# The last two tiles of two attentions: tile 14 turned into its own scores' banks, and the last inverse sums ahead of the last copy

## The chip, the cores and the metric

The kernel runs on one core of a Trainium2 chip. Its time is the device time of one execution in microseconds. Engines are called PE (TensorE), DVE (VectorE), ACT (ScalarE), POOL (GpSimd) and SP (SyncE, which issues the loads). PSUM, where PE writes its results, has eight banks of 512 float32 per partition.

## What is computed

A small perceiver of depth 2 on two batches of 64 latent rows of width 256, with a context of 1024 rows for each batch. Six residual blocks follow one another, each on a layer norm of the running `x`:

```python
x = x + _L0_xattn_ref(ctx_1024, _layernorm(x), ...)   # cross attention, 16 heads of 64, 4 key heads, q and k rms-normed
x = x + _L0_attn_ref(_layernorm(x), ...)              # a scan and a small feed-forward
x = x + _L0_ffn_ref(_layernorm(x), ...)               # 8 experts, the best 2
x = x + _L1_xattn_ref(_layernorm(x), ctx_1024, ...)   # cross attention, 16 heads of 16
x = x + _L1_attn_ref(_layernorm(x), ...)              # self attention with a transformed score
x = x + _L1_ffn_ref(_layernorm(x), ...)               # a shared expert and 16 experts, the best 2
```

The change touches the two cross attentions, which both compute:

```python
scores = einsum(q, k)                  # 64 queries x 16 heads against 1024 keys, for each of 2 batches
attn = softmax(scores, axis=-1)
out = einsum(attn, v)
```

All of it is in float32.

## The kernel before

Each engine's program is written out by hand, in the order in which it runs; engines meet only at named semaphores. The cross attentions are called attention 0 and attention 1 (`l` is 0 or 1). Each goes through 16 tiles (`TILES`): a tile has 128 rows, which are two heads of one batch with 64 queries each, and all 1024 keys of that batch.

For tile `i` the steps are:

- `score(l, i)` on PE (L475 in attention 0, L494 in attention 1): two products of 128 x 512 into `scores(l, i)`, one of two pairs of PSUM banks that take turns (`wide_ps`; `bank_a` and `bank_b` are the one pair, `bank_c` and `bank_d` the other).
- `row_max` on DVE (L1028): the negated maximum of each row.
- `exp` on ACT (L826): exponentials into `prob` in SBUF, and each row's sum, which a second short instruction reads out of the accumulator.
- `p_turn` on PE (L515): 16 transposes of `prob`, the even ones into the bank `tr_ps[0]` and the odd ones into `tr_ps[1]`. These two banks serve all tiles, so each tile waits until both of the tile before have been copied out.
- `pt_even` on ACT (L836) and `pt_odd` on DVE (L1055): the copies of the two banks to `pt` in SBUF.
- `pv` on PE (L550, L557): the product with the values. Four tiles make a group `g`, whose product is issued in four parts, one beside each later tile.

The inverse of the row sums is made once for each group: `inv_sum` on DVE (L1037, L1039 or L1042) takes reciprocals into `acc`, `inv_spread` on PE (L538) turns and spreads them over the partitions into `inv_bank(g)`, `inv_read` on ACT copies them, and `pv_read` on DVE multiplies them with the product. For the last group `inv_bank` is the first half of `bank_c`:

```python
def inv_bank(g):
    return bank_c[:, 0:D] if g == 3 else pv_ps[g % 2][:, D:2 * D]
```

`attention(l)` exists on PE, ACT and DVE. Each is a loop over steps in which tile `i` is scored and tile `i - 2` turned. The last steps have no scores left: on PE come the transposes of tile 14, the third part of `pv` of group 2, the transposes of tile 15, the last part of `pv` of group 2, the spread of group 3 and all four parts of its `pv`. Behind attention 0 stands the output projection (L625), and then products for attention 1 that fill PE (L420, L403) while DVE does layer norms. Behind attention 1 stand its output projection (L714), the self attention and the 17 experts (L590, L769).

Of the kernel before, what the change touches and what calls it, by code (L numbers as in the profile page):

```python
# [27 lines left out]
B, T, D = 2, 64, 256  # L28
KT = D // P
S = 1024  # L30
NKEY = S // P
# [5 lines left out]
TILES = B * H0 // 2  # L37
# [41 lines left out]
def build(nc, t):  # L79

    with ExitStack() as ctx:
        known = {}

        def sem(name):

            if name not in known:
                known[name] = nc.alloc_semaphore(name=name)
            return known[name]
# [126 lines left out]
        def pt_half(i, x):  # L215

            at = (i % 2) * P + x * T
            return pt[:, (i // 2) % 4, :, at:at + T]

        def moe_bank(n):  # L220

# [139 lines left out]
        def _(pe):  # L361
# [142 lines left out]
            def p_turn(l, i):  # L504

                pe.wait_ge(sem(f"exp{l}"), i + 1)
                if i == 0:
                    pe.wait_ge(sem(("kn0", "v1")[l]), NCTX)
                else:
                    pe.wait_ge(sem(f"pt_even{l}"), i)  # L510
                    pe.wait_ge(sem(f"pt_odd{l}"), i)
                for kt in range(NKEY):
                    for x in range(2):
                        at = slice(64 * x, 64 * x + 64)
                        mm = pe.transpose(tr_ps[x][:, kt * T:(kt + 1) * T],  # L515
                                          prob[at, i % 3, kt * P:(kt + 1) * P], ident[at, at])
                        if kt == NKEY - 1:
                            mm.then_inc(sem(f"p_turn{l}"), 1)

            def inv_spread(l, g):  # L520

                pe.wait_ge(sem(f"inv_sum{l}"), g + 1)
                if g >= 2:
                    pe.wait_ge(sem(f"pv_read{l}"), g - 1)
                elif g == 0 and l == 0:
                    pe.wait_ge(sem("kT0"), NCTX // 2)
                    pe.wait_ge(sem("v0"), NCTX)
                elif g == 0:
                    pe.wait_ge(sem("kT1"), 8)
                for j in range(4):  # L530
                    if l == 0:
                        half = slice(D0 * (j // 2), D0 * (j // 2 + 1))
                        out = inv_bank(g)[half, (j % 2) * P:(j % 2 + 1) * P]
                        inv = acc[:, D0 * j:D0 * (j + 1)]
                    else:
                        out = inv_bank(g)[32 * j:32 * j + 32, 0:P]
                        inv = acc[:, 32 * j:32 * j + 32]
                    mm = pe.matmul(out, inv, ident, start=True, stop=True)  # L538
                mm.then_inc(sem(f"inv_spread{l}"), 1)
# [234 lines left out]
        def _(act):  # L774
# [54 lines left out]
            def pt_even(l, i):  # L829
# [3 lines left out]
                    act.wait_ge(sem("wkv_split1"), 2)  # L833
                if i >= 8 and i % 4 == 0:
                    act.wait_ge(sem(f"pv{l}"), i // 4 - 1)
                act.activation(pt_half(i, 0), tr_ps[0][:].rearrange("p (k q) -> p k q", k=NKEY),  # L836
                               ACT.Copy).then_inc(sem(f"pt_even{l}"), 1)

            def inv_read(l, g):
# [122 lines left out]
        def _(dve):  # L962
# [85 lines left out]
            def pt_odd(l, i):  # L1048
# [3 lines left out]
                    dve.wait_ge(sem("wkv_split1"), 2)  # L1052
                if i >= 8 and i % 4 == 0:
                    dve.wait_ge(sem(f"pv{l}"), i // 4 - 1)
                dve.tensor_copy(pt_half(i, 1), tr_ps[1][:].rearrange("p (k q) -> p k q", k=NKEY)  # L1055
                                ).then_inc(sem(f"pt_odd{l}"), 1)

            def pv_read(l, g):
# [14 lines left out]
            def attention(l):  # L1073
                for i in range(TILES + 7):
                    if i < TILES and (l == 1 or i >= 2):
                        row_max(l, i)
                    if l == 1 and i == 1:
                        dve.tensor_tensor(x_bias[:], xs[:], row("bo1"), ALU.add).then_inc(sem("x_bias0"), 1)
                    if 2 <= i < TILES + 2:
                        pt_odd(l, i - 2)  # L1080
                    if i >= 5 and i % 4 == 1 and i < TILES + 4:
                        inv_sum(l, (i - 5) // 4)
                    if i >= 10 and i % 4 == 2:
                        pv_read(l, (i - 10) // 4)
# [289 lines left out]
```

## Time and profile before

| | us |
|---|---|
| median of 3 runs | 214.85 |
| the three runs | 214.85, 214.1, 217.44 |
| the profiled execution | 214.25 |
| its span, from the first to the last instruction | 212.3 |
| PE busy in the span | 193.8 (91%) |
| DVE busy | 132.8 (63%) |
| ACT busy | 110.9 (52%) |
| POOL busy | 31.5 (15%) |

Busy shares are averages over stages with different limits. PE's busy time counts matmuls of which the ends are modelled, so a busy PE is not PE at its peak. All instants in the text are microseconds from the span's start in the one profiled execution.

### The profile page before, as it was taken

Reading aid. Unit: us, or ns where it says so; the run is one execution under the profiler, and the core shown is the slowest. Engines: PE = TensorE matmul, PEld = TensorE weight load, DVE = VectorE, ACT = ScalarE, POOL = GpSimd, SP = SyncE. Lnnn points to the kernel's source line nnn. Section 1 sums busy time; section 2 is a strip of 40 time slices with the busy share of each in tenths; the row PEclk is TensorE's granted clock in tenths of the full one; section 3 lists DMA queues with packets and bytes.
Section 4 is the critical chain, followed back from the end, with each engine's and each line's share of the span. In section 5 each row is a group of like instructions: output and inputs, shape, how many; then the busy total and the mean of one; then the engine's idle time right before and its main releaser. Section 6 shows DMA issues by size and latency. Waiting matters only on the chain.

```text
span 212.3 us, 4444 instructions
## 1 busy us (share of the span) xinstructions
PE 193.8 (91%) x1750; PEld 142.3 (67%) x1750; DVE 132.8 (63%) x291; ACT 110.9 (52%) x227; POOL 31.5 (15%) x39
## 2 busy tenths in 40 slices
PE   7699999889999999999999998999997875889993
PEld 6467878445565656889897984465665753679991
DVE  2466574589676763265355637988996354577774
ACT  2674757788676762044263476988786122022220
POOL 1239996700000000021000100000000010100000
PEclk9999999999999999999999999999999999999999
DMA  6999000000000000590000002992006400000000
GB/s 181 374 417 352 1 5 2 0 0 3 3 0 0 3 0 3 211 377 8 0 0 5 2 0 49 445 428 121 3 3 223 200 0 0 3 2 0 0 3 25
DMA packets 4035, 18.32 MB, mean 86 GB/s; under 512 B 808, under 2 KB 1712, under 8 KB 2992
## 3 DMA queue, kind: packets, MB, share of 16 engines
q1 hardware_dynamic: 4016, 18.05, 22.2%
q8 instruction: 14, 0.23, 0.5%
q14 instruction: 5, 0.04, 0.1%
HBM read 17.91 MB, written 0.13 MB: 85 GB/s over the span
## 4 chain that ended last, share of the span: by engine, by line
PE 74%; DVE 10%; issue 7%; ACT 5%; DMA 2%; POOLq 0%; POOL 0%; SPq 0%; DVEq 0%
PE bank L385 10%; PE bank L515 7%; PE wide L475 7%; PE bank L590 7%; PE bank L550 6%; PE wide L494 6%; PE bank L403 5%; PE bank L420 5%; PE wide L590 4%; DVE nmx L1028 3%; PE bank L769 3%; PE bank L557 3%; ACT prob L826 2%; DMA wkv_raw<-in_wkv 2%; DVE pt L1055 2%
## 5 line engine op out<-in xcount | busy, mean ns | idle before, releaser
L1028 DVE TENSOR_REDUCE nmx<-wide 128x1 f32<-128x1024 f32 x32 | 39.1, 1224 | 13.5 <-PE wide L475 7.9
L826 ACT ACTIVATE prob<-wide,nmx 128x1024 f32<-128x1024 f32 x32 | 35.6, 1114 | 5.4 <-DVE nmx L1028 4.8
L515 PEld LDWEIGHTS bank<-consts,prob 64*128 64x128 f32 x512 | 20.4, 138 | 22.4 <-issue 20.7
L836 ACT ACTIVATE pt<-bank 128x512 f32<-128x512 f32 x32 | 19.1, 597 | 13.2 <-PE bank L515 13.0
L515 PE MATMUL bank<-consts,prob 64*128 64x64 f32 x512 | 22.0, 225 | 3.5 <-DVE pt L1055 2.6
L319 POOL TENSOR_TENSOR sm<-sm,half 128x1 f32<-128x1 f32 x8 | 4.4, 552 | 138.9 <-DVE sm L975 133.4
L1055 DVE COPY pt<-bank 128x512 f32<-128x512 f32 x32 | 21.8, 683 | 3.8 <-PE bank L515 3.7
L475 PE MATMUL wide<-kT,qT 64*128 64x512 f32 x64 | 18.1, 641 | 1.4 <-ACT prob L826 0.8
L590 PEld LDWEIGHTS bank<-zT,wgu 128*128 128x128 f32 x136 | 17.5, 191 | 2.0 <-issue 1.4
L590 PE MATMUL bank<-zT,wgu 128*128 128x128 f32 x136 | 18.0, 276 | 0.8 <-DVE hid L1278 0.7
L494 PE MATMUL wide<-kT,qT 64*128 64x512 f32 x64 | 17.8, 636 | 0.3 <-ACT prob L826 0.2
L327 POOL TENSOR_TENSOR krs<-kss,half 128x4 f32<-128x4 f32 x16 | 16.0, 1010 | 7.9 <-DVE kss L1011 7.9
L550 PE MATMUL bank<-pt,vals 128*64 128x256 f32 x128 | 16.5, 386 | 0.0
L957 ACT ACTIVATE hid<-bank 128x128 f32<-128x128 f32 x17 | 4.7, 277 | 17.7 <-PE bank L590 17.7
L385 PE MATMUL bank<-wkv_hi,ctx_hi 128*128 128x512 f32 x32 | 11.2, 430 | 1.6 <-ACT ctx_hi L865 1.6
L797 ACT ACTIVATE kT<-bank,cols 128x512 f32<-128x512 f32 x8 | 5.5, 688 | 12.5 <-PE bank L403 12.5
L806 ACT ACTIVATE vals<-bank 128x256 f32<-128x256 f32 x16 | 6.1, 384 | 11.1 <-PE bank L420 11.1
L769 PE MATMUL bank<-wdn,hid 128*128 128x256 f32 x34 | 10.1, 384 | 0.7 <-DVE acc L1291 0.7
L550 PEld LDWEIGHTS bank<-pt,vals 128*64 128x64 f32 x128 | 8.4, 136 | 3.2
L385 PE MATMUL bank<-wkv_lo,ctx_hi 128*128 128x512 f32 x32 | 10.1, 395 | 0.1
L1020 DVE TENSOR_TENSOR kn<-bank,krs 128x256 f32<-128x256 f32 x16 | 6.7, 420 | 5.3 <-POOL krs L327 5.3
L385 PE MATMUL bank<-wkv_hi,ctx_lo 128*128 128x512 f32 x32 | 10.0, 395 | 0.0
(195 smaller groups left out, 334.8 us busy)
## 6 DMA issues: line engine op xcount, KB each, us to landing
wgu<-in_wgu SPq DMA_DIRECT2D x1, 2304.0 KB, 15.8
wdn<-in_wdn SPq DMA_DIRECT2D x1, 2176.0 KB, 8.6
w<-in_w SPq DMA_DIRECT2D x2, 1024.0 KB, 8.1
wgu<-in_wgu SPq DMA_DIRECT2D x1, 2048.0 KB, 10.8
ctx_raw<-in_ctxT SPq DMA_DIRECT2D x3, 512.0 KB, 8.4
wq<-in_wq SPq DMA_DIRECT2D x1, 1024.0 KB, 7.6
wo<-in_wo SPq DMA_DIRECT2D x1, 1024.0 KB, 12.5
watt<-in_watt SPq DMA_DIRECT2D x1, 1024.0 KB, 4.7
```

The costliest lines, as they stand in the source:

```text
L327: pool.tensor_tensor(krs[:, i % 2], kss[:, i % 2], half[:, 0:4], ALU.pow).then_inc(sem("krs"), 1)
L385: mm = pe.matmul(kv_bank(i)[:], a[:, k, sl], w[:, k, :], start=(n == 0 and k == 0), stop=(n == 2 and k == KT - 1))
L475: mm = pe.matmul(scores(0, i)[:, c * 512:(c + 1) * 512], qT0[at:at + 64, b, 2 * r:2 * r + 2, :], kT0[at:at + 64, pair, b * S + c * 512:b * ...
L494: mm = pe.matmul(scores(1, i)[:, c * 512:(c + 1) * 512], qT1[at:at + 64, b, KT * c + ft, 2 * (j % 2):2 * (j % 2) + 2], kT1[at:at + 64, ft, ...
L515: mm = pe.transpose(tr_ps[x][:, kt * T:(kt + 1) * T], prob[at, i % 3, kt * P:(kt + 1) * P], ident[at, at])
L550: mm = pe.matmul(pv_ps[g % 2][64 * j:64 * j + 64, 0:256], v[:, (2 * hf + j) * D0:(2 * hf + j + 1) * D0], pt[:, (2 * g + j) % 4, kt, :], st ...
L590: mm = pe.matmul(out, lhs(k), rhs(k), start=(k == 0), stop=(k == n - 1))
L769: pe.matmul(banks[2 + m % 2][:, 0:D], hid[:, m % 2, 1, :], wdn[:, m, :], start=True, stop=True).then_inc(sem("exp_dn"), 1)
L826: act.activation(prob[:, i % 3], scores(l, i)[:], ACT.Exp, bias=nmx[:, l, i:i + 1], accum_out=sums[:, l, i:i + 1]).then_inc(sem(f"exp{l}"), 1)
L836: act.activation(pt_half(i, 0), tr_ps[0][:].rearrange("p (k q) -> p k q", k=NKEY), ACT.Copy).then_inc(sem(f"pt_even{l}"), 1)
L1028: dve.tensor_reduce(nmx[:, l, i:i + 1], scores(l, i)[:], AX.X, ALU.max, negate=True).then_inc(sem(f"nmx{l}"), 1)
L1055: dve.tensor_copy(pt_half(i, 1), tr_ps[1][:].rearrange("p (k q) -> p k q", k=NKEY)).then_inc(sem(f"pt_odd{l}"), 1)
```

## The change

In both attentions, tile 14's transposes write into the two banks that held tile 14's scores, `turned_bank(l, 14, x)`, and no longer into `tr_ps`. They wait for exponential 14 only. Tile 15's transposes write into `tr_ps` as before, and wait for the copies of tile 13. The copies of tile 14 read from the new place. The spread of group 3 in attention 0 writes into `bank_c`, one of the banks which there hold the turned tile 14, so it waits for both copies of tile 14 as well. On DVE `inv_sum(l, 3)` moves from behind the copy of tile 15 to ahead of it.

```diff
+        def turned_bank(l, i, x):
+
+            return scores(l, i)[:, x * 512:(x + 1) * 512] if i == TILES - 2 else tr_ps[x][:]
...
                 pe.wait_ge(sem(f"exp{l}"), i + 1)
                 if i == 0:
                     pe.wait_ge(sem(("kn0", "v1")[l]), NCTX)
-                else:
-                    pe.wait_ge(sem(f"pt_even{l}"), i)
-                    pe.wait_ge(sem(f"pt_odd{l}"), i)
+                elif i != TILES - 2:
+                    pe.wait_ge(sem(f"pt_even{l}"), min(i, TILES - 2))
+                    pe.wait_ge(sem(f"pt_odd{l}"), min(i, TILES - 2))
                 for kt in range(NKEY):
                     for x in range(2):
                         at = slice(64 * x, 64 * x + 64)
-                        mm = pe.transpose(tr_ps[x][:, kt * T:(kt + 1) * T],
+                        mm = pe.transpose(turned_bank(l, i, x)[:, kt * T:(kt + 1) * T],
                                           prob[at, i % 3, kt * P:(kt + 1) * P], ident[at, at])
...
                 if g >= 2:
                     pe.wait_ge(sem(f"pv_read{l}"), g - 1)
+                    if g == 3 and l == 0:
+                        pe.wait_ge(sem("pt_even0"), TILES - 1)
+                        pe.wait_ge(sem("pt_odd0"), TILES - 1)
...
-                act.activation(pt_half(i, 0), tr_ps[0][:].rearrange("p (k q) -> p k q", k=NKEY),
+                act.activation(pt_half(i, 0), turned_bank(l, i, 0).rearrange("p (k q) -> p k q", k=NKEY),
                                ACT.Copy).then_inc(sem(f"pt_even{l}"), 1)
...
-                dve.tensor_copy(pt_half(i, 1), tr_ps[1][:].rearrange("p (k q) -> p k q", k=NKEY)
+                dve.tensor_copy(pt_half(i, 1), turned_bank(l, i, 1).rearrange("p (k q) -> p k q", k=NKEY)
                                 ).then_inc(sem(f"pt_odd{l}"), 1)
...
+                    if i == TILES + 1:
+                        inv_sum(l, 3)
                     if 2 <= i < TILES + 2:
                         pt_odd(l, i - 2)
-                    if i >= 5 and i % 4 == 1 and i < TILES + 4:
+                    if i >= 5 and i % 4 == 1 and i < TILES:
                         inv_sum(l, (i - 5) // 4)
```

DVE's instructions at the end of attention 0 before the change: the row maximum of tile 15 (`nmx`), the copies of tiles 13, 14 and 15 (`pt`), the reciprocals and their spread to `acc`, and the two reads of `pv` products (`oT`).

```order
81 L1028 TENSOR_REDUCE nmx<-wide 128x1 [waits score0]
82 L1055 COPY pt<-bank 128x8x64 [waits p_turn0] x3
83 L1037 RECIPROCAL rsum<-sums 128x4 [waits inv_spread0,exp0]
84 L1039 COPY acc<-rsum 128x256 [waits dve_link]
85 L1063 TENSOR_TENSOR oT<-bank,x_96 128x4x64 [waits pv0,inv_all] x2
```

The same place on DVE after the change; line numbers are higher by seven.

```order
81 L1035 TENSOR_REDUCE nmx<-wide 128x1 [waits score0]
82 L1062 COPY pt<-bank 128x8x64 [waits p_turn0]
83 L1062 COPY pt<-wide 128x8x64 [waits p_turn0]
84 L1044 RECIPROCAL rsum<-sums 128x4 [waits inv_spread0,exp0]
85 L1046 COPY acc<-rsum 128x256 [waits dve_link]
86 L1062 COPY pt<-bank 128x8x64 [waits p_turn0]
87 L1070 TENSOR_TENSOR oT<-bank,x_96 128x4x64 [waits pv0,inv_all] x2
```

The copy of tile 14 now reads a `wide` bank, and the reciprocals and `acc` stand between it and the copy of tile 15.

PE's instructions at the end of attention 0 before the change, from the transposes of tile 14 (`prob`) to the spread (`acc`):

```order
186 L515 MATMUL bank<-consts,prob 128x64 [waits pt_odd0,pt_even0,exp0]
187 L515 MATMUL bank<-consts,prob 128x64 x15
188 L550 MATMUL bank<-pt,vals 64x256 [waits pt_odd0,pt_even0]
189 L550 MATMUL bank<-pt,vals 64x256 x3
190 L515 MATMUL bank<-consts,prob 128x64 [waits pt_odd0,pt_even0,exp0]
191 L515 MATMUL bank<-consts,prob 128x64 x15
192 L550 MATMUL bank<-pt,vals 64x256 [waits pt_odd0,pt_even0]
193 L550 MATMUL bank<-pt,vals 64x256 x3
194 L538 MATMUL wide<-consts,acc 64x128 [waits pv_read0,inv_sum0]
```

The same place on PE after the change:

```order
186 L519 MATMUL wide<-consts,prob 128x64 [waits exp0]
187 L519 MATMUL wide<-consts,prob 128x64 x15
188 L557 MATMUL bank<-pt,vals 64x256 [waits pt_odd0,pt_even0]
189 L557 MATMUL bank<-pt,vals 64x256 x3
190 L519 MATMUL bank<-consts,prob 128x64 [waits pt_odd0,pt_even0,exp0]
191 L519 MATMUL bank<-consts,prob 128x64 x15
192 L557 MATMUL bank<-pt,vals 64x256 [waits pt_odd0,pt_even0]
193 L557 MATMUL bank<-pt,vals 64x256 x3
194 L545 MATMUL wide<-consts,acc 64x128 [waits pt_even0,pt_odd0,pv_read0,inv_sum0]
```

No matmul changes its place; two waits leave tile 14's transposes and two come to the spread. In attention 1 the order changes in the same way, except that the spread gets no new wait.

## Rows read from the trace of the kernel before

**Rows 1.** The summary page: granted TensorE clock in 40 slices, and the ending chain.

```profile
PEclk9999999999999999999999999999999999999999
...
PE 74%; DVE 10%; issue 7%; ACT 5%; DMA 2%; POOLq 0%; POOL 0%; SPq 0%; DVEq 0%
```

**Rows 2.** Timeline, end of attention 0, PE: start us, us, instruction, [idle before <-releaser].

```profile
76.70 1.08 PE L550 MATMUL bank<-pt,vals 128*64 128x256 f32 x8
78.30 0.71 PE L515 MATMUL bank<-consts,prob 64*128 64x64 f32 x16 [0.51 <-DVE pt L1055]
78.94 1.08 PE L550 MATMUL bank<-pt,vals 128*64 128x256 f32 x8
79.95 0.71 PE L515 MATMUL bank<-consts,prob 64*128 64x64 f32 x16
...
81.89 0.66 PE L538 MATMUL wide<-consts,acc 128*64 128x128 f32 x8 [0.22 <-DVE acc L1039]
```

**Rows 3.** Timeline, end of attention 0, DVE.

```profile
80.73 0.69 DVE L1055 COPY pt<-bank 128x512 f32<-128x512 f32 x1 [1.00 <-PE bank L515]
81.34 0.17 DVE L1037 RECIPROCAL rsum<-sums 128x4 f32<-128x4 f32 x1
81.54 0.29 DVE L1039 COPY acc<-rsum 128x256 f32<-128x256 f32 x1
```

**Rows 4.** Timeline, end of attention 0, ACT: the last exponential's accumulator.

```profile
78.60 0.19 ACT L826 ACTIVATION_READ_ACCUMULATOR prob<-wide,nmx 128x1 f32 x1
```

**Rows 5.** Timeline, end of attention 1, PE.

```profile
160.46 0.64 PE L557 MATMUL bank<-pt,vals 128*32 128x128 f32 x16
162.12 0.72 PE L515 MATMUL bank<-consts,prob 64*128 64x64 f32 x16 [1.02 <-DVE pt L1055]
...
163.71 0.71 PE L515 MATMUL bank<-consts,prob 64*128 64x64 f32 x16 [0.30 <-DVE pt L1055]
164.35 0.65 PE L557 MATMUL bank<-pt,vals 128*32 128x128 f32 x16
165.62 0.43 PE L538 MATMUL wide<-consts,acc 128*32 128x128 f32 x8 [0.62 <-DVE acc L1042]
165.86 1.93 PE L557 MATMUL bank<-pt,vals 128*32 128x128 f32 x64
```

**Rows 6.** Timeline, end of attention 1, DVE.

```profile
161.29 0.68 DVE L1055 COPY pt<-bank 128x512 f32<-128x512 f32 x1
...
164.46 0.69 DVE L1055 COPY pt<-bank 128x512 f32<-128x512 f32 x1 [0.90 <-PE bank L515]
...
165.27 0.29 DVE L1042 TENSOR_TENSOR acc<-rsum,consts 128x128 f32<-128x128 f32 x1
```

**Rows 7.** Timeline, end of attention 1, ACT: the accumulators of exponentials 14 and 15.

```profile
159.91 0.19 ACT L826 ACTIVATION_READ_ACCUMULATOR prob<-wide,nmx 128x1 f32 x1
...
162.42 0.19 ACT L826 ACTIVATION_READ_ACCUMULATOR prob<-wide,nmx 128x1 f32 x1
```

**Rows 8.** Groups by line and form: busy us, mean ns of one, idle before.

```profile
L789 ACT ACTIVATE kT<-wide 128x512 f32<-128x512 f32 x6 | 3.7, 610 | 0.0
L436 PE MATMUL wide<-consts,kn 128*128 128x128 f32 x24 | 3.7, 275 | 0.0
...
L436 PE MATMUL bank<-consts,kn 128*128 128x128 f32 x8 | 1.3, 280 | 0.0
L789 ACT ACTIVATE kT<-bank 128x512 f32<-128x512 f32 x2 | 1.2, 608 | 0.9 <-PE bank L436 0.9
```

**Rows 9.** Busy us of each engine in two stretches, granted clock, DMA share, GB/s.

```profile
86.00:126.00 40.00, 39.72 (x249) 35.12 (x249) 20.41 (x65) 16.55 (x36) 2.76 (x5) 1.00 0.21 80
174.00:186.00 12.00, 8.37 (x53) 6.73 (x52) 5.35 (x21) 2.61 (x10) 0.55 (x1) 1.00 0.01 1
```

**Rows 10.** Timeline, PE: matmuls of 128x256 that keep the engine busy.

```profile
1.19 4.27 PE L583 MATMUL bank<-decays 128*128 128x256 f32 x12 [1.19 <-DVE decays L1113]
...
180.26 2.32 PE L583 MATMUL bank<-oT 128*128 128x256 f32 x10
```

## What was predicted before the changed kernel ran

> **What bounds the kernel now.** I read the summary page first. Its chain of work that ended last lies to 74% on TensorE (PE), and the transposes of line 515 with the two value products are among its largest lines; the granted clock is at its top tenth in all 40 slices [rows 1]. So a microsecond that PE stands still inside the attentions is a microsecond of the kernel, if the work behind it hangs on PE. Then I read PE's timeline at the end of each attention, and beside it VectorE (DVE) and ScalarE (ACT) in the same stretch. I number each attention's tiles 0 to 15; one tile's transposes are a group of 16 matmuls at line 515, and a quarter of a value product is a `pv` part.
>
> In attention 0 PE ends the `pv` part that began at 76.70 and then waits 0.51 us for DVE's copy of tile 13 before it transposes tile 14, at 78.30. Tile 15's transposes start at 79.95 with no wait. The spread of the last inverse sums (L538) waits 0.22 us for DVE's `acc` and starts at 81.89 [rows 2]. DVE has the cause: it copies tile 15 at 80.73, and only then turns to the inverse sums, whose second operation starts at 81.54 [rows 3], although the last exponential had its accumulator read out at 78.60 + 0.19 = 78.79 [rows 4].
>
> Attention 1 has shorter `pv` parts, so the same pattern costs more: PE waits 1.02 us ahead of tile 14's transposes (162.12), 0.30 ahead of tile 15's (163.71) and 0.62 ahead of the spread (165.62) [rows 5]. DVE's copy of tile 13 runs from 161.29 to 161.97 and PE starts 0.15 after its end; the copy of tile 15 starts 0.75 after that tile's transposes began, at 164.46, and `acc` follows at 165.27 [rows 6].
>
> **The change, attention 0.** Tile 14 is turned into the two banks of its own scores. Its transposes then need only exponential 14, over since long before the last exponential ended [rows 4]. A `pv` part that lasts 1.08 gives way to the next instruction 1.01 after its start (78.94 to 79.95 [rows 2]). So tile 14's transposes start at 76.70 + 1.01 = 77.71 in place of 78.30: **0.59 us gained**. The group and the `pv` part behind it keep their pitch of 0.64 (78.30 to 78.94) and 1.01: tile 15's transposes start at 77.71 + 1.65 = 79.36. They need exponential 15 (78.79) and the copies of tile 13 (over by 78.30, where PE had waited for them), no longer those of tile 14. The spread could start at 79.36 + 1.65 = 81.01. It now needs three things. Its `acc`: on DVE the two operations of the inverse sums stand ahead of the copy of tile 15; the copy of tile 14 starts at 77.71 + 0.75 = 78.46 and ends 0.69 later at 79.15; of the sums, the second operation started 0.81 after the copy ahead of it and lasted 0.29 [rows 3], so `acc` is ready at 78.46 + 1.10 = 79.56. The copies of tile 14 (the wait that the change adds on PE, since the spread writes into one of those banks): 79.15. The reads of the `pv` product before: unchanged. None is late, so the spread starts at 81.01 and not 81.89: **0.88 us gained in all**. What is late next is DVE's copy of tile 15, which `pv` of group 3 needs: it starts 79.36 + 0.78 = 80.14 (the 0.78 is 80.73 - 79.95 [rows 2, 3]), ends 0.69 later at 80.83, and PE would pass its wait at 80.98, still before that `pv` comes up at 81.5.
>
> **Attention 1.** Here a `pv` part lasts 0.64 and gives way about 0.07 earlier, as in attention 0 (1.08 against 1.01). Tile 14's transposes can start at 160.46 + 0.57 = 161.03; exponential 14 was read out at 159.91 + 0.19 = 160.10 [rows 7]. That is 1.09 earlier. Tile 15's transposes would be due at 161.03 + 0.64 + 0.57 = 162.24, but exponential 15 ends at 162.42 + 0.19 = 162.61 [rows 7]. **This is the wait that takes the place of the old ones**: with a hand-over of 0.06 (as from `acc`, 165.27 + 0.29 = 165.56, to the spread at 165.62 [rows 5, 6]) they start at 162.67, which leaves 1.04 gained. Exponential 15 itself cannot come earlier: row maximum 15 waits for scores 15, which stand on PE ahead of everything that changes. The spread is due at 162.67 + 0.64 + 0.57 = 163.88. DVE copies tile 14 behind tile 13, from 161.9 to about 162.6, and then turns to the sums: the reciprocal at 162.67, `acc`'s operation 0.20 later (81.34 to 81.54 [rows 3]) for 0.29, so `acc` is ready at 163.16, no wait. So the spread starts 1.74 earlier than 165.62. Now the copy of tile 15 is what is late: it starts at 162.67 + 0.75 = 163.42, ends 0.69 later at 164.11 [rows 6], and PE starts 0.15 behind its end, at 164.26, where `pv` of group 3 began at 165.86 [rows 5]. The spread has 0.24 of work, so `pv` was due at 164.12 and waits about 0.14. **1.60 us gained.**
>
> The wait that moves on DVE (the inverse sums need exponential 15, and tile 15's copy is queued behind them) costs nothing: the copy's own transposes wait for the same exponential and take 0.75 until the copy may start, while the sums are done 0.49 after it. ACT's copies of tiles 14 and 15 keep their place in its queue behind exponential 15. That engine then is asked for tile 14's copy at 162.61 in place of 162.83, and for tile 15's at 163.4; neither ends after DVE's.
>
> **Copies and transposes on other banks.** The trace has no copy of turned tiles out of the scores' banks. The nearest are ACT's key copies of the same size: 610 ns out of a `wide` bank and 608 out of a narrow one; PE's key transposes take 275 ns into a wide bank and 280 into a narrow one [rows 8]. I take a difference of zero. The bounds are 0.01 us either way for each of two copies and two transpose groups.
>
> **One rule against the rows.** A transposes group that started with no wait, tile 15's in attention 0, lasted 0.71, as long as the ones that had waited (0.72 and 0.71), so I keep a pitch of 0.64 for all [rows 2, 5]. The Trainium skill (TensorE: Matmul & The Clock Gate, Part 2: What happens when you issue a matmul) says that TensorE pulls weight loads ahead of matmuls still in flight; with the wait gone the first loads could go ahead, and by an estimate from it two groups in attention 0 would be 0.05 shorter each, which would make the sum 2.58. The row at 79.95 speaks for 2.48.
>
> **After the attentions.** Both tails are followed by work that hangs on PE's last `pv` part, so the gain should pass through: PE is busy 39.72 of the 40 us between 86 and 126 [rows 9], and the loads that SyncE issues there wait for the same `pv`. No instruction is added on a busy engine; PE loses waits at one place and gets two at the spread.
>
> **The sum.** 0.88 + 1.60 = 2.48 us. The profiled execution took 214.25 us (a span of 212.3 and 1.95 around it), which gives 211.77. The median of the three runs shown is 214.85, 0.6 above the profiled one, and from it the same sum gives 212.37. Between them I take **212.1 us**, 1.2% under before.
>
> **Rivals.**
> *Half of it is given back.* DVE's layer norms hang on the output projection, and PE's products between the attentions are filler ordered by hand; if DVE and not PE sets that stretch, and something there does not move with it, the 0.88 is lost and only 1.60 stays: 212.65 by the profiled time, 213.25 by the median. For it: PE and DVE meet closely at several of those transposes. Against it: both start from the same `pv`, and PE stands still only 0.28 of 40 us [rows 9]. 9 in 100.
>
> *The change does not do what it says.* If the wait ahead of tile 14 was for something other than the copy of tile 13, PE stands as long as before and the time stays at 214.25 to 214.85. Against it: PE started 0.15 behind the end of that copy, with the copy named as releaser in both attentions, and exponential 14 was over 2.0 us before 162.12 [rows 2, 5 to 7]. 4 in 100.
>
> *PE's clock or pace falls behind the attentions, slower than before.* Behind attention 1, from 174 to 186, PE is busy only 8.37 of 12 us, in pieces between waits for DVE and ACT, still at a granted clock of 1.00 [rows 9]. The whole stretch moves 2.5 us. The dearest pace that this trace shows for like work are the twelve 128x256 matmuls at the very start, 4.27 / 12 = 0.356 us each, against 2.32 / 10 = 0.232 for the same shape at 180.26 [rows 10], 53% more. If the work of 174 to 186 ran at that pace, it would cost 8.37 x 0.53 = 4.4 us, and the time would be 211.77 + 4.4 = 216.2. It decides from 2.48 / 0.53 = 4.7 us of PE work at the slow pace, and reaches 2% slower than before at (4.3 + 2.48) / 0.53 = 12.8 us. Against it: the change makes PE's pauses fewer, and those of before cost it no clock. 5 in 100. The Trainium skill (TensorE: Matmul & The Clock Gate, What's actually happening) says that the lower level is the default and that an engine that has been idle falls back to it, at an instant that does not follow the kernel's own start; by that rule a stretch with pauses could fall on the other side merely by being moved. The granted clock of 1.00 in that stretch does not bear it out so far.
>
> **How the numbers follow.** The forecast (a gain of 2.3 to 2.6 us) has 80 in 100; the remaining 2 are for a larger gain through something not seen here. The forecast alone gives 211.65 to 212.55. The runs shown spread from 214.1 to 217.44, so the median of a few runs can lie some tenths higher or lower than the sum; with that and the half gain the range is **210.9 to 213.9**. About 2% is what a measurement of this kernel can tell from no change. More than 2% faster is under 210.55 and needs 4.3 us, which only a measurement against high runs of before would show: 0.08. More than 2% slower, over 219.1: 0.02. Within 2%: 0.90.
>
> **What the profile of the changed kernel would show.** PE enters tile 14's transposes straight behind the `pv` part in both attentions, with no idle time shown. In attention 0 nothing is waited for until the output projection. In attention 1 tile 15's transposes wait some 0.4 us with an exponential as releaser, the spread waits for nothing, and the first `pv` of group 3 waits about 0.1 us for the copy of tile 15. From the `pv` part ahead of tile 14's transposes to the spread it is 81.89 - 76.70 = 5.19 us in attention 0, and should be 4.31; to `pv` of group 3 in attention 1 it is 165.86 - 160.46 = 5.40, and should be 3.80. The prediction is wrong if tile 14's transposes still wait, if tile 15's copy on DVE comes later than 0.8 us behind its transposes' start, or if a lower clock shows behind 170 us.

## The result: 1.5 to 2.0 us, where 2.48 were forecast

| | before | after |
|---|---|---|
| median of the comparison | 215.5 us (20 runs, 213.67 to 217.44) | 213.5 us (20 runs, 212.44 to 215.93) |
| ratio of the runs, 95% interval | | 0.9929 [0.9902, 0.9956] |
| profiled execution | 214.25 us, span 212.3 | 212.44 us, span 210.5 |

The ratio is a gain of 0.7%, or 1.5 us; the medians lie 2.0 apart, the profiled executions 1.81. The ratio leaves out a few executions of either kernel in which the whole program ran slower, and the medians count all 20. The direction was right and the sum too large: 211.77 was due for the profiled execution.

**The tails did what the sum said.** PE's timeline at the end of attention 0 after the change (start us, us, instruction, idle before and releaser), which answers to [rows 2]:

```profile
76.27 1.08 PE L557 MATMUL bank<-pt,vals 128*64 128x256 f32 x8
77.28 0.71 PE L519 MATMUL wide<-consts,prob 64*128 64x64 f32 x16
77.92 1.08 PE L557 MATMUL bank<-pt,vals 128*64 128x256 f32 x8
78.94 0.71 PE L519 MATMUL bank<-consts,prob 64*128 64x64 f32 x16
79.58 1.08 PE L557 MATMUL bank<-pt,vals 128*64 128x256 f32 x8
80.49 0.66 PE L545 MATMUL wide<-consts,acc 128*64 128x128 f32 x8
```

Both waits are gone. From the `pv` part to the spread it is 80.49 - 76.27 = 4.22 us, where 5.19 stood before and 4.31 was predicted. The last `pv` part gives way 0.91 after its start rather than 1.01 (80.49 - 79.58), which is the difference. The gain is 0.97.

DVE in the same stretch, which answers to [rows 3]:

```profile
78.06 0.69 DVE L1062 COPY pt<-wide 128x512 f32<-128x512 f32 x1 [0.35 <-PE wide L519]
78.67 0.17 DVE L1044 RECIPROCAL rsum<-sums 128x4 f32<-128x4 f32 x1
78.87 0.29 DVE L1046 COPY acc<-rsum 128x256 f32<-128x256 f32 x1
79.71 0.69 DVE L1062 COPY pt<-bank 128x512 f32<-128x512 f32 x1 [0.55 <-PE bank L519]
```

Tile 14's copy now reads `wide` and takes the same 0.69 as tile 15's from a narrow bank, and `acc` is ready at 79.16, 1.33 before the spread. ACT's copy out of `wide` took 0.59 against 0.60 from the other bank, and PE's transposes 0.71 into either. So the term taken as zero for other banks was zero. The transposes that now start with no wait lasted 0.71 at a pitch of 0.64, so the 0.05 for each group that the prediction had set against its rows did not come.

PE at the end of attention 1, which answers to [rows 5]:

```profile
160.21 0.64 PE L564 MATMUL bank<-pt,vals 128*32 128x128 f32 x16
160.78 0.71 PE L519 MATMUL wide<-consts,prob 64*128 64x64 f32 x16
161.43 0.65 PE L564 MATMUL bank<-pt,vals 128*32 128x128 f32 x16
162.42 0.71 PE L519 MATMUL bank<-consts,prob 64*128 64x64 f32 x16 [0.35 <-ACT prob L833]
163.06 0.65 PE L564 MATMUL bank<-pt,vals 128*32 128x128 f32 x16
163.52 0.40 PE L545 MATMUL wide<-consts,acc 128*32 128x128 f32 x8
164.04 1.95 PE L564 MATMUL bank<-pt,vals 128*32 128x128 f32 x64
```

From the `pv` part to `pv` of group 3: 164.04 - 160.21 = 3.83, against 5.40 before and 3.80 predicted. Tile 14's transposes follow with no wait; tile 15's wait 0.35 for the exponential (about 0.4 predicted); the spread waits for nothing. `pv` of group 3 starts 0.12 after the spread's end (163.52 + 0.40 = 163.92; 0.14 predicted), 0.84 behind the start of tile 15's copy on DVE:

```profile
163.20 0.69 DVE L1062 COPY pt<-bank 128x512 f32<-128x512 f32 x1 [0.30 <-PE bank L519]
```

The copy ends at 163.20 + 0.69 = 163.89, and 0.15 of hand-over follow. The gain is 1.57. Together the tails gave 0.97 + 1.57 = 2.54 us, where 2.48 was the forecast.

**What was lost lies between them.** I set each instruction of PE after the change against the same one of before. The offset of its start, after minus before:

```
place                                         offset us
start of the work (initial loads)             -0.43
attention 0, tile 14's transposes             -1.02
spread of attention 0, and on to 142 us       -1.40 to -1.43
attention 1, last matmul of the pv part       -0.15
end of attention 1's loop (pv part)           -0.25
attention 1, tile 14's transposes             -1.34
attention 1, spread                           -2.10
pv of group 3, and on to the end              -1.82
```

The first 0.43 is no part of the change (the first loads landed earlier in this execution). Between 86 and 126 the 0.97 stays whole. The tails' gains repeat in other traces of the changed kernel: in e5, e12, e1, e11, e9 and e13 (below) 0.96 to 0.97 and 1.57. At 142 PE stops. The timeline of PE after the change, in the middle of attention 1:

```profile
140.48 0.66 PE L519 MATMUL bank<-consts,prob 64*128 64x64 f32 x16
141.07 0.64 PE L564 MATMUL bank<-pt,vals 128*32 128x128 f32 x15
142.72 0.30 PE L564 MATMUL bank<-pt,vals 128*32 128x128 f32 x1 [1.01 <-issue]
142.95 1.13 PE L498 MATMUL wide<-kT,qT 64*128 64x512 f32 x4
```

The same place before the change:

```profile
141.90 0.66 PE L515 MATMUL bank<-consts,prob 64*128 64x64 f32 x16
142.49 0.64 PE L557 MATMUL bank<-pt,vals 128*32 128x128 f32 x16
143.07 1.13 PE L494 MATMUL wide<-kT,qT 64*128 64x512 f32 x4
```

A `pv` part is 16 matmuls behind one wait. Here the fifteenth runs and the sixteenth comes 1.28 us late, with no releaser but "issue", which is how the profile marks idle time for which it shows no cause. (It counts 1.01 idle, as it lets the fifteenth run longer; the 1.28 is from start to start.) My reading is that PE had no instruction to run. PE was 1.42 ahead (141.07 against 142.49) and is 0.12 ahead at the next scores (142.95 against 143.07). This is larger than all that the tail of attention 0 gained. So of 2.54 us, 1.28 were lost, 0.10 of it regained in the loop, and 0.43 came from the start: 2.54 - 1.28 + 0.10 + 0.43 = 1.79, against 1.81 in the times. Without the 0.43, which is luck of this execution, it would be 1.36, near the 1.5 of the ratio.

**What PE waited for.** The page of after counts the packets of each queue:

```profile
q1 hardware_dynamic: 4016, 18.05, 22.1%
q8 instruction: 14, 0.23, 0.5%
```

14 packets of 16 KB bring the instructions of an engine. Only PE has many: 1750 matmuls and 1750 weight loads, 250 for each packet, where DVE has 291 instructions and ACT 227 in all. From this I take q8 to be PE's. One of them falls into the stretch of 128 to 144, in which the two loads of `wgu` (4.35 MB) use all that the DMA engines have. Busy time by engine, then clock, DMA share and GB/s, after the change:

```profile
128.00:132.00 4.00, 3.31 (x32) 1.85 (x31) 2.91 (x4) 3.14 (x8) 0.00 (x0) 1.00 0.45 152
132.00:136.00 4.00, 3.78 (x42) 1.78 (x40) 3.62 (x5) 3.74 (x8) 0.00 (x0) 1.00 1.05 438
136.00:140.00 4.00, 3.66 (x64) 2.38 (x64) 3.97 (x7) 3.62 (x7) 0.00 (x0) 1.00 0.98 418
140.00:144.00 4.00, 2.99 (x44) 1.69 (x42) 1.90 (x3) 2.53 (x5) 0.00 (x0) 1.00 0.87 368
```

Below is a reading of my own from the DMA records of all traces. A pass is one matmul with its weight load, numbered from 0 at the start. "fetch" is when the block's packet started on q8. The earliest that it did was at pass 981 (e8, e9), so "late" is the fetch less pass 981's start; the instant at which PE asks for the packet stands in no row. Pass 1078, the sixteenth matmul above, is taken for the first of the block. "stop" is its start less that of pass 1077, where it is over the usual 0.01. All in us.

```
kernel                 pass 981  fetch   late  pass 1078  stop  fetch to 1078
before                 136.90    139.53  +2.63  142.87    none  3.34
e7_before_look         136.75    139.40  +2.64  142.72    none  3.33
e4_sums_only           137.08    139.77  +2.69  143.05    none  3.28
e2_before_paced        136.42    137.38  +0.96  142.39    none  5.01
e8_before_late         136.73    136.55  -0.18  142.70    none  6.15
e14_before_shift       136.09    136.65  +0.56  142.58    none  5.93
after                  135.48    140.23  +4.75  142.72    1.28  2.49
e5_after_look          135.80    140.62  +4.83  143.04    1.28  2.42
e6_after_look2         135.41    140.03  +4.62  142.38    1.01  2.35
e12_after_again        135.63    139.75  +4.12  142.06    0.46  2.30
e3_banks_only          136.43    140.76  +4.34  143.12    0.73  2.36
e10_after_late         135.64    139.35  +3.71  141.79    0.19  2.44
e1_after_paced         136.40    138.51  +2.11  142.37    none  3.86
e11_after_paced2       135.67    137.68  +2.01  141.65    none  3.97
e9_after_shift         134.51    134.50  -0.02  141.01    none  6.51
e13_after_shift5       134.73    137.76  +3.03  141.22    none  3.46
e15_after_shift_paced  135.17    137.13  +1.96  141.66    none  4.53
```

In all six traces with a stop PE goes on 2.30 to 2.49 us after the packet started; in all eleven without one the packet had started at least 3.28 ahead. Before, there was a margin of 3.34 - 2.49 = 0.85 us, which no row of the page shows. After, PE comes 1.42 earlier and the packet 0.70 later: 1.42 + 0.70 - 0.85 = 1.27, the size of the stop.

### The profile page after: what moved, and what is told of

Its sections match the earlier page's. It is cut to its first block, busy times and chain, and to the rows that moved or that the text cites. A ratio compares the mean times of both kernels' runs of the same rounds, so it can differ in the third digit from the quotient of the medians.

```text
span 210.5 us, 4443 instructions
## 1 busy us (share of the span) xinstructions
PE 194.3 (92%) x1750; PEld 143.8 (68%) x1750; DVE 133.0 (63%) x291; ACT 111.0 (53%) x227; POOL 31.2 (15%) x39
## 4 chain that ended last, share of the span: by engine, by line
PE 75%; DVE 8%; issue 7%; ACT 5%; DMA 2%; SPq 0%; POOLq 0%; POOL 0%; DVEq 0%
PE bank L389 11%; PE bank L557 7%; PE bank L519 7%; PE wide L479 7%; PE bank L597 7%; PE wide L498 6%; PE bank L407 5%; PE bank L424 5%; PE wide L597 4%; PE bank L564 4%; PE bank L776 3%; DVE nmx L1035 3%; ACT prob L833 3%; DMA ctx_raw<-in_ctxT 2%; PE wide L684 2%
## 5 line engine op out<-in xcount | busy, mean ns | idle before, releaser
L519 PEld LDWEIGHTS bank<-consts,prob 64*128 64x128 f32 x480 | 19.1, 138 | 20.1 <-issue 17.9
L843 ACT ACTIVATE pt<-bank 128x512 f32<-128x512 f32 x30 | 17.9, 598 | 12.9 <-PE bank L519 12.6
L519 PE MATMUL bank<-consts,prob 64*128 64x64 f32 x480 | 20.5, 224 | 2.0 <-DVE pt L1062 0.8
L1062 DVE COPY pt<-bank 128x512 f32<-128x512 f32 x30 | 20.4, 681 | 0.9 <-PE bank L519 0.8
L564 PE MATMUL bank<-pt,vals 128*32 128x128 f32 x256 | 9.9, 276 | 1.1 <-issue 1.0
L557 PEld LDWEIGHTS bank<-pt,vals 128*64 128x64 f32 x128 | 9.1, 136 | 2.6
```

Of the source, the lines that this page charges most:

```text
L519: mm = pe.transpose(turned_bank(l, i, x)[:, kt * T:(kt + 1) * T], prob[at, i % 3, kt * P:(kt + 1) * P], ident[at, at])
L557: mm = pe.matmul(pv_ps[g % 2][64 * j:64 * j + 64, 0:256], v[:, (2 * hf + j) * D0:(2 * hf + j + 1) * D0], pt[:, (2 * g + j) % 4, kt, :], st ...
L564: mm = pe.matmul(pv_ps[g % 2][32 * j:32 * j + 32, 0:P], v[:, f:f + 32], pt[:, (2 * g + j // 2) % 4, kt, (j % 2) * P:(j % 2 + 1) * P], star ...
L843: act.activation(pt_half(i, 0), turned_bank(l, i, 0).rearrange("p (k q) -> p k q", k=NKEY), ACT.Copy).then_inc(sem(f"pt_even{l}"), 1)
L1062: dve.tensor_copy(pt_half(i, 1), turned_bank(l, i, 1).rearrange("p (k q) -> p k q", k=NKEY)).then_inc(sem(f"pt_odd{l}"), 1)
```

## The experiments

The theory at the outset: the stop is the fetch of an instruction block that queues behind the `wgu` loads. The rivals: the stop belongs to the changed order itself (it would stay whatever the loads do), or it is chance and the tails' gain is smaller in the median than in one profile.

**The loads in pieces.** `e1_after_paced` and `e2_before_paced` make the same edit in after and in before:

```
-            load("wgu0", wgu[:, 0:8], ...)
-            load("wgu1", wgu[:, 8:17], ...)
+            for n in range(E1 + 1):
+                if n >= 3:
+                    sp.wait_ge(sem("score1"), min(n, TILES))
+                load(f"wgu{n}", wgu[:, n], t["wgu"][:, n])
...
-                    loaded(pe, "wgu0" if n < 8 else "wgu1")
+                    loaded(pe, f"wgu{n}")
```

> The changed kernel, with the two loads of the expert weights wgu (2.0 and 2.3 MB, which fill the DMA engines from 129 to 142 us) cut into 17 loads of one expert each, the fourth to the last each waiting for one more tile's scores of attention 1. Theory F (instruction fetch): in the changed kernel PE stopped for 1.01 us at 142.72 with nothing to wait for because the next block of its instructions came late behind the wgu loads; so the stop is gone here, no fetch of PE's is late between 128 and 165 us, and the ratio to before falls from 0.993 to 0.988 or less (2.5 us). Rival R (chance of one execution, or a mark of profiling): pacing the loads changes nothing, the ratio stays near 0.993, and a stop without a releaser may show again.

> The kernel before with the same 17 paced loads and nothing else. Theory F: executions of before suffer such stops too, though its profiled one did not, so its median falls somewhat, by 0.3 to 1.0 us (ratio 0.995 to 0.999), and e1 against e2 is 2.5 us apart (0.988). Rival R: ratio 1.000, and e1 against e2 is 1.5 us apart as after against before was.

e1: 212.24 us against 215.91, ratio 0.9839 [0.9785, 0.9894]. e2: 215.24, ratio 0.9989 [0.9949, 1.0029]. e1's timeline of PE has the `pv` part whole, and its windows show the loads thinned out:

```profile
142.00 0.64 PE L566 MATMUL bank<-pt,vals 128*32 128x128 f32 x16
142.57 1.13 PE L500 MATMUL wide<-kT,qT 64*128 64x512 f32 x4
```

```profile
136.00:140.00 4.00, 3.66 (x53) 2.00 (x56) 3.96 (x7) 3.71 (x7) 0.00 (x0) 1.00 0.82 275
140.00:144.00 4.00, 4.00 (x73) 2.35 (x67) 3.08 (x5) 3.25 (x6) 0.00 (x0) 1.00 0.44 132
```

PE is busy 4.00 of 4 us from 140 to 144 rather than 2.99. Pacing takes the stop out of the changed kernel and does nothing for the one before, so the stop is no property of the changed order alone. One part of e1's expectation missed: the packet was still 2.11 us late, only not late enough to stop PE. What I had also supposed, that executions of before suffer such stops and make its spread, found no support: e2 is level with before.

**Each half of the change alone.** `e3_banks_only` is after with the sums put back; `e4_sums_only` is before with them moved:

```
 e3, on after                                  e4, on before
-  if i == TILES + 1:                         +  if i == TILES + 1:
-      inv_sum(l, 3)                          +      inv_sum(l, 3)
-  if i >= 5 and i % 4 == 1 and i < TILES:    -  if i >= 5 and i % 4 == 1 and i < TILES + 4:
+  if ... and i < TILES + 4:                  +  if ... and i < TILES:
```

> The first part of the change alone: tile 14 turned into its scores' banks, the last inverse sums behind tile 15's copy as before. By the working of the prediction attention 0 gains 0.59 us and attention 1 1.02 (the spread then waits for the sums, which start behind tile 15's copy at 164.11), 1.6 us in all, ratio 0.9925; with one fetch stop of about 1.2 us as in the changed kernel, 0.4 us, ratio 0.998. If the first part brought all of it and the sums nothing, the tails would be shorter by 2.5 us here too.

> The second part of the change alone: the last inverse sums ahead of tile 15's copy, tile 14 turned into the shared banks as before. By the working of the prediction attention 0 gains 0.29 us at the spread, and attention 1 about 0.56 (the spread no longer waits, the product of group 3 waits for tile 15's copy), 0.85 us in all, ratio 0.996. With one fetch stop 0.3 us slower than before, ratio 1.0015.

e3: 214.22, ratio 0.9926 [0.9891, 0.9961]. e4: 214.5, ratio 0.9942 [0.9902, 0.9981]. PE at the end of attention 1 in e3:

```profile
161.18 0.71 PE L519 MATMUL wide<-consts,prob 64*128 64x64 f32 x16
...
162.82 0.71 PE L519 MATMUL bank<-consts,prob 64*128 64x64 f32 x16 [0.35 <-ACT prob L833]
163.47 0.65 PE L564 MATMUL bank<-pt,vals 128*32 128x128 f32 x16
164.75 0.43 PE L545 MATMUL wide<-consts,acc 128*32 128x128 f32 x8 [0.64 <-DVE acc L1049]
165.00 1.27 PE L564 MATMUL bank<-pt,vals 128*32 128x128 f32 x40
```

and in e4:

```profile
162.30 0.72 PE L515 MATMUL bank<-consts,prob 64*128 64x64 f32 x16 [1.02 <-DVE pt L1055]
...
163.89 0.71 PE L515 MATMUL bank<-consts,prob 64*128 64x64 f32 x16 [0.30 <-DVE pt L1055]
164.53 0.65 PE L557 MATMUL bank<-pt,vals 128*32 128x128 f32 x16
164.99 0.40 PE L538 MATMUL wide<-consts,acc 128*32 128x128 f32 x8
```

The banks take away tile 14's wait and leave the spread's (0.64, as 0.62 before); the sums do the reverse. By PE's offsets the banks are worth 0.59 in attention 0 and 1.01 in attention 1 (165.86 - 160.46 = 5.40 before, 165.00 - 160.61 = 4.39 in e3), the sums 0.39 and 0.56. The halves add up to the whole: 0.97 and 1.57. e3 has the stop (0.73), e4 has none. The tails of e3 gain 0.65 us more than those of e4, and the two measure alike, which is of the stop's size, though the two intervals alone could hide as much. e3's ratio is the one expected without a stop (0.9925), while its trace has one; 1.60 - 0.73 = 0.87 us lie at the upper end of its interval, so that the ratio agrees is no evidence.

**Single looks at the same two kernels.** `e5_after_look` and `e6_after_look2` are after, `e7_before_look` is before, unedited.

> The changed kernel as it is, one more profiled execution. Theory F (fetch behind the wgu loads): the fetch of PE's instruction block that is due near matmul 1005 is late again, or late in some executions, and where it starts later than about matmul 1040 PE stops at matmul 1078 for 0.7 to 1.3 us. Rival R (chance, unrelated to loads): a stop of the same kind sits at another matmul or in a stretch without loads.

> The same again. If all of its executions have the stop at matmul 1078 and none of before has, the change itself brings it on; if some of each, it is chance of the queue under load.

> The kernel before as it is, one more profiled execution. Theory F with chance: its fetch near matmul 1005 can be late too, with the same stop at matmul 1078. If the change brings the stop on: never here, the fetch stays at matmul 1005.

After stopped again at the same matmul, for 1.28 us (212.79) and 1.01 us (212.12). Before did not stop. So the stop is no chance of one execution; its size varies. e7 took 216.38 us for another reason, told below.

**The loads held back.** `e8_before_late` and `e10_after_late` add one line ahead of the first `wgu` load:

```
+            sp.wait_ge(sem("score1"), 6)
             load("wgu0", ...)
```

> The kernel before with the two wgu loads issued about 10 us later, when 6 tiles of attention 1 have their scores (near 140 us), so that they fill the DMA engines from 142 to 156 us. Theory F: the fetch near matmul 1005 comes on time and there is no stop at matmul 1078; the fetches due near matmuls 1115 and 1224 (145 and 152 us in before) come later by matmuls than in all other runs, and a stop may sit at the ends of their blocks. Rival R: fetches stay at matmuls 1115 and 1224, or the one near 1005 still is late.

> The changed kernel with the two wgu loads issued when 6 tiles of attention 1 have their scores, near 139 us. Theory F: the fetch that was at pass 1047 in the changed kernel comes at about pass 981 as in the late loads of the kernel before, and there is no stop at pass 1078; the next fetches come later than passes 1091 and 1231. Rival R: a stop at pass 1078 all the same.

In e8 the packet started as PE reached pass 981, 136.54, with nothing else moving, and no later block had a stop either; e8 took 216.35 us, at the lower clock told of below for e7. In e10 the packet was still 3.71 late, and the stop was 0.19: this expectation missed. e10 took 212.52 us. Its loads do not explain all of the 3.71. PE reached pass 981 at 135.63, the loads were issued at 136.27, and the DMA engines moved nothing at all from 133.59 until the first packet of `wgu` at 137.24:

```profile
134.00:137.00 3.00, 2.66 (x39) 1.39 (x36) 2.86 (x4) 2.78 (x5) 0.00 (x0) 1.00 0.00 0
137.00:139.00 2.00, 1.94 (x32) 1.08 (x31) 1.97 (x5) 1.74 (x5) 0.00 (x0) 1.00 0.91 262
```

So the packet let at least 1.6 us pass in which no load was in its way, where that of e8 had started.

**The blocks' limits shifted.** `e9_after_shift` puts 24 instructions into PE's stream at the start, which compute nothing that is used, so that every block ends 12 passes earlier in the program:

```
+            for _ in range(6):
+                pe.matmul(banks[0][:, 0:16], decays_flat[:, 0:P], decays_flat[:, 0:16],
+                          start=True, stop=True)
```

> The changed kernel with 6 small extra matmuls (128x16) in PE's pause at the start, which are 12 matmul passes and 12 weight loads, 24 more PE instructions ahead of everything else; they compute nothing that is used. Theory F (the stop is the end of a block of 256 instructions whose successor has not come): the block ends 12 matmul passes earlier in the program, so the stop, if the fetch is late here too, is no longer ahead of the last pass of that value product (pass 1078 by the count without the extra ones) but ahead of pass 1066, inside the transposes before it. Rival R (something tied to that value product or to the instant): the stop stays ahead of pass 1078, near 142.7 us.

211.16 us, span 209.2, and no stop. The packet came on time, at 134.49, so nothing could stop at pass 1066, and that part of the expectation stays untested. It came in the midst of the loads, of which the first packet had started at 132.93:

```profile
132.00:134.50 2.50, 2.28 (x28) 1.14 (x28) 2.13 (x4) 2.46 (x4) 0.00 (x0) 1.00 1.15 482
```

What it shows is that the stop goes with an edit that touches neither the loads nor anything near the place, and that full queues do not always hold the packet up.

**The two cures in rounds.** `e11_after_paced2` repeats e1, `e12_after_again` is after unedited, `e13_after_shift5` repeats e9; then `e14_before_shift` (the 24 instructions in before) and `e15_after_shift_paced` (both cures in after).

> The changed kernel with the 17 paced wgu loads once more, beside the changed kernel alone on the same chip. Theory F: no stop; it is 1.0 to 1.3 us faster than the changed kernel (ratio 0.995 to it), 0.984 to 0.989 to before. Rival R: the same time as the changed kernel.

> The changed kernel as it is, in the same rounds. Theory F: the stop of 1.0 to 1.3 us ahead of pass 1078 again, ratio to before 0.990 to 0.993.

> The changed kernel with the 6 small extra matmuls (24 PE instructions) at the start again, now timed. Theory F (fetch behind the wgu loads): the fetch that is due near pass 981 comes 12 passes earlier and before the loads hold it, no stop, so nearly all of the 2.5 us reach the end: ratio to before 0.986 to 0.989, and below the changed kernel's 0.993. Rival R (the stop was chance): 0.993.

> The kernel before with the same 6 small extra matmuls. Theory F: before's profiled executions had no stop, so nothing is won: ratio 0.997 to 1.002, and the changed kernel with the shift is 2.5 us (0.988) below this one. Rival: the extra matmuls themselves bring about 1 us (0.995), for instance through the clock at the start, and explain the fast execution with the shift.

> Both cures in the changed kernel, the shift and the 17 paced loads. Theory F: they remove the same stop, so it is as fast as either alone, ratio 0.985 to 0.989. If they add up to 0.982 or less, one of them does something else as well.

| run | edit | us | ratio to before | stop in its trace |
|---|---|---|---|---|
| first comparison | after | 213.5 | 0.9929 [0.9902, 0.9956] | 1.28 |
| e12 | after | 213.2 | 0.9927 [0.9888, 0.9966] | 0.46 |
| e1 | after, paced | 212.24 | 0.9839 [0.9785, 0.9894] | none |
| e11 | after, paced | 212.81 | 0.9895 [0.983, 0.996] | none |
| e13 | after, shifted | 212.56 | 0.9865 [0.9823, 0.9907] | none |
| e15 | after, both | 212.52 | 0.9862 [0.9821, 0.9902] | none |
| e2 | before, paced | 215.24 | 0.9989 [0.9949, 1.0029] | none |
| e14 | before, shifted | 215.52 | 1.0028 [0.9993, 1.0063] | none |

Two edits that have nothing in common but the packet give much the same, and both together no more than either, as they would if they cure one and the same thing. Neither helps before. All four cured versions lie below both measurements of after, by 0.3 to 0.9%, though some of the intervals overlap; a stop of 0.5 to 1.3 us is 0.2 to 0.6%. The means are 0.9865 for the four and 0.9928 for the two, 1.4 us apart, but they come from rounds on different chips. The one pair timed side by side is e11 and e12: 0.4 us apart by the medians, where e11's expectation said 1.0 to 1.3, and their intervals do not tell them apart. e12's stop was 0.46, where 1.0 to 1.3 was expected. e13's expectation missed too in its mechanism: the packet was 3.03 late all the same, and PE did not stop because it had started 3.46 ahead of pass 1078. The cured tails are worth e1/e2 = 0.985 and e13/e14 = 0.984, some 3.3 us, where 2.5 was expected. For e13 and e14 a part is the granted clock: six of e14's 12 runs were below 0.99 and none of e13's six, and among runs at 0.992 the two are 2.4 us apart. For e1 and e2 such runs are still 3.1 apart, which I give no cause. PE in e13, where after has its stop:

```profile
141.20 0.64 PE L564 MATMUL bank<-pt,vals 128*32 128x128 f32 x16
141.77 1.13 PE L498 MATMUL wide<-kT,qT 64*128 64x512 f32 x4
```

The cured kernels beat the kernel before clearly; that they beat the change as made rests on rounds set side by side and on the traces without a stop.

## Why the prediction was wrong, and where it was right

- **Attention 0, 0.88.** Measured 0.97. The mechanism, the order of waits and the releasers are as said; e3 and e4 split it into 0.59 (0.59 said) and 0.39 (0.29 said): the 0.10 too much is the last `pv` part, which gives way 0.91 and not 1.01 after its start when the spread has no wait.
- **Attention 1, 1.60.** Measured 1.57, split into 1.01 (1.02 said) and 0.56 (0.56 said). The exponential of tile 15 became the new wait (0.35), and tile 15's copy the last thing that `pv` of group 3 needs.
- **Other banks, zero.** Measured zero within 0.01.
- **"After the attentions", the step that failed.** It said that the gain of attention 0 should pass through, since PE is busy there and the loads hang on the same `pv`. That holds from 86 to 142: the offset is constant to 0.03. I then took attention 1's loop for a piece that merely moves, and looked only at waits that the profile names. The loop has a supply that no semaphore shows, PE's instructions, and that came 4.75 us late instead of 2.63 while PE came earlier. Of 2.54 us gained in the tails 1.28 went there in the profiled execution, and 1.28, 1.01 and 0.46 in three more of the same kernel.
- **Half given back.** The rival had nearly the right size (0.88 against 1.28) and the wrong place and cause: DVE between the attentions took nothing. As a mechanism it is refuted.
- **No effect.** Refuted: the waits went, as the releasers had said.
- **The clock behind attention 1.** In the profile of after the stretch of 174 to 186 kept 1.00, as before [rows 9]. As a mechanism it is real in kernels of both kinds, which the prediction had only feared for the changed one (e7, below). Its share in the comparison is not shown; in the round of e12 four of 12 runs of after and four of 16 of before had a mean granted clock below 0.99, which speaks for a small one.
- **The range** of 210.9 to 213.9 holds 213.5, but by the width given for other reasons; the forecast's own 211.65 to 212.55 does not. Some 0.65 us of the miss is the base: before's median is 215.5 over 20 runs, and the sum had started from 214.85 and less.

**What stays open.** Why the packet is late. The loads have a part in it: thinning them out brings it from 2.63 to 0.96 before (e2) and from 4.75 to 2.11 after (e1), and holding them back to -0.18 before (e8). They are not the whole cause: in e10 it did not start in 1.6 us in which nothing moved, and in e9 it started on time at 482 GB/s. With like loads, and no instructions added at the start, it is 1.0 to 3.9 us later in kernels with the change of banks than in those without it (2.6 to 2.7 against 4.1 to 4.8 with the loads as they were), though the loads are issued at the same distance ahead of PE's work; no run settles why. Three packets of 18 KB on one DMA engine, 0.69 us each, would be about that difference with the loads as they were, but not in e10. That the packet's lateness stops PE rests on the 17 traces above and on two cures, not on an edit that holds up the packet alone.

## What to carry to other kernels

Read a local gain from the waits at its place, as here: it held to 0.1 us. But before carrying it through a long stretch, look at what that stretch is fed by beside semaphores. Here the instruction packets shared the DMA engines with bulk loads, and a packet that had started 3.3 us ahead of its first instruction before the change started 2.5 ahead after it. A gap with "issue" as its releaser in the middle of like instructions behind one wait points to it. Look for an instruction packet shortly ahead of the gap, try the bulk loads in pieces, and time that apart from the change.

## What the runs showed of the hardware

**Instructions arrive by DMA and can be late.** The numbers are above: 16 KB per packet, its start up to 4.8 us behind pass 981 while the queues move some 430 GB/s, PE at a stand for 0.19 to 1.28 us in six of 17 traces. The Trainium skill (Runtime: NRT & Kernel Launch, Instruction fetch mechanics) says that instructions are refilled in 16 KiB blocks of 256 through a DMA queue of the engine, and that crossing a block's limit is mostly hidden. The packets agree in size; "mostly hidden" holds for all blocks of before, where PE has no "issue" gap over 0.15 us, and fails by 1.28 us for one of after.

**The granted clock can fall behind attention 1, in either kernel.** Before, unedited, in e7: the ten matmuls of 128x256 and the windows around them.

```profile
178.86 0.47 PE L740 MATMUL wide<-consts,att 128*128 128x128 f32 x1 [2.20 <-ACT att L948]
179.71 1.22 PE L743 MATMUL wide<-att_v_sb,att 128*128 128x256 f32 x2 [0.38 <-DVE att L1256]
180.73 4.47 PE L583 MATMUL bank<-oT 128*128 128x256 f32 x10
```

```profile
174.00:178.00 4.00, 2.66 (x19) 2.12 (x17) 1.50 (x6) 1.63 (x6) 0.00 (x0) 1.00 0.00 0
178.00:182.00 4.00, 2.76 (x6) 2.04 (x7) 1.51 (x5) 0.49 (x2) 0.00 (x0) 0.60 0.00 0
182.00:186.00 4.00, 3.63 (x10) 2.49 (x8) 1.04 (x5) 0.00 (x0) 0.55 (x1) 0.55 0.02 4
```

The same ten took 2.32 us at a granted clock of 1.00 [rows 10], so in e7 they ran at the lower of the two levels, 1.2 GHz. PE had stood 2.20 us for ACT and 0.38 for DVE ahead of them. It had stood as long in the profile of before, which kept 1.00:

```profile
179.01 0.33 PE L740 MATMUL wide<-consts,att 128*128 128x128 f32 x1 [2.19 <-ACT att L948]
179.73 0.70 PE L743 MATMUL wide<-att_v_sb,att 128*128 128x256 f32 x2 [0.39 <-DVE att L1256]
```

Until there PE in e7 was 0.16 us ahead of that profile, and at the end 2.14 behind: the fall cost 2.3 us. e8 and e11 show the same 4.47, and e10 and e12 to e15 between 3.51 and 4.01, so the fall comes in both kernels. It goes with much of the spread: in the comparison the three runs of after at a mean clock of 0.999 or more average 212.6 us, the six below 0.99 214.7. The Trainium skill (TensorE: Matmul & The Clock Gate, What's actually happening) says that the lower level is the default and an idle engine falls back to it, at an instant that does not follow the kernel's start; the traces agree: e7 shows 0.60 and 0.55 where the first profile of the same program kept 1.00 after the same pauses.
